# An attention stage whose four last normalizations move from ScalarE to VectorE, with three jobs put into other slots

## The chip, the cores and the metric

The kernel runs on one core of one Trainium2 chip. Its time is the device time of that core in microseconds, median of three executions. A core has TensorE (matrix products and transposes, into PSUM), VectorE, ScalarE and GpSimd (elementwise work, reductions), and SyncE, which issues the DMAs here. Each engine takes its instructions in program order and waits on semaphores for the others.

## The reference, cut to what matters

A decoder layer over 16 batches of 512 tokens with 256 channels. It has three parts, and each ends in a normalization over the channels: a gated long convolution with an MLP, self-attention of 16 heads with cross-attention to 64 context tokens, and a low-rank feed-forward. The change lies in the second part.

```python
x = _layernorm(x + _L0_attn_ref(x, ...), axis=-1)
x = _layernorm(x + _L0_xattn_ref(x, ctx_512, ...), axis=-1)
x = _layernorm(x + _L0_ffn_ref(x, ...), axis=-1)

def _layernorm(x, axis=-1, eps=1e-05):
    m = jnp.mean(x, axis=axis, keepdims=True)
    v = jnp.var(x, axis=axis, keepdims=True)
    return (x - m) / jnp.sqrt(v + eps)

def _L0_xattn_ref(x, cross_input, Wk, bk, ...):        # 16 heads of 16
    q, k, v = _heads(x @ Wq + bq), _heads(x @ Wk + bk), _heads(x @ Wv + bv)
    att = jnp.where(causal, q @ k.T * scale, -inf)
    y = softmax(att) @ v
    qc, kc, vc = _heads(x @ Wcq + bcq), _heads(cross_input @ Wck + bck), _heads(cross_input @ Wcv + bcv)
    y = y + softmax(qc @ kc.T * scale) @ vc
    return merge_heads(y) @ Wp + bp
```

## The kernel before

The kernel is a chain of stages with a barrier between them: `project`, `longconv`, `mlp`, `attend`, `ffn`. `attend` takes the span from 820 to about 2013 us. It works on one batch per iteration `b`, from -2 to 15, and an iteration has 44 slots, written out by hand in the table `SLOTS`. In a middle iteration four batches are in work at once: the projections of batch b+2 (`lead`), scores and context attention of batch b+1 (`front`), softmax weights and outputs of batch b, and the tail of batch b-1.

Every engine walks the same slots and takes from each what is its own. A name in the table is a job; all jobs share three PSUM banks `ps_j` in turn, in the order of the table, so a job waits until the job three names earlier has been read out. The jobs of which the prediction speaks:

- `t0 t1`: TensorE transposes the input of batch b+2 (four transposes), ScalarE copies the result to `x_hi`, VectorE subtracts for `x_lo` (L1598). `q0 k0 q1 k1` project from both; q0 waits for the reading out of t0 and t1. ScalarE writes a high part, VectorE the rest (L1612), ScalarE a middle part, GpSimd a low part (L1524).
- `y0 y1`: the same three steps for the attention output of batch b-1 (`yt_hi`, `yt_lo`, L1648); `p0 p1` project from it, and VectorE adds to `r` and takes the statistics.
- `s0` to `s7` are context scores. VectorE finds their maxima (L1631) and shifts them (`sd`, L1634), `w0` to `w7` transpose them and ScalarE takes the exponential (`ptc`, L1445).
- `n0` to `n3`: TensorE transposes the row maxima of a group of four heads (`mneg`, L1306), once all 11 scores of the group (44 in all) have their maxima. A DMA puts them beside the queries.

Besides the jobs, slot u holds the weights of unit u (L1357, exponential by ScalarE to `pt`, cut to the causal part by GpSimd, L1571) and score u (L1345, with its maximum by VectorE, L1708). Scores have two banks, so score u waits for maximum u-2. Every five slots come outputs (L1373), later their turning (L1381), and VectorE's division.

After p1 in slot 15, GpSimd computes the factor of the normalization and the shift `-mean * factor` in `ln_root` (slot 16), and ScalarE applies both, one quarter of `r` in each of slots 19 to 22 (L1468). SyncE then stores `r`. For the last batch this follows the loop.

Of the kernel before, what the change touches and what calls it, by code (L numbers as in the profile page):

```python
# [25 lines left out]
ALU = mybir.AluOpType  # L26
ACT = mybir.ActivationFunctionType
# [3 lines left out]
B, T, D = 16, 512, 256  # L31
# [13 lines left out]
def wait(eng, sem, value):  # L45

    if not isinstance(value, int) or value > 0:
        eng.wait_ge(sem, value)
# [620 lines left out]
def mlp(nc, x, x2_d, gw, xv_all, x1_d, early, c_ident, c_heads, w_qkcv, w_ctx, w_proj, b_qkc, b_ck, b_rows, ctx_t):  # L669

    with ExitStack() as ctx:
# [278 lines left out]
        def _(dve):  # L950
# [90 lines left out]

SLOTS = """c0 c1 kc v0,n3 v1 t0 t1 y0 y1 q0 s0 k0 s1 p0 s2 p1 s3,n0 q1 w0 k1 vc w1 w2 w3,o0 n1,s4 r0 o1 s5 r1
           s6 - s7 - - w4 w5 w6,o2 w7 r2,o3 n2 r3 - - -""".split()
SLOTS = [[j for j in names.split(",") if j != "-"] for names in SLOTS]
# [21 lines left out]
def attend(nc, x1_d, ctx_t, early, parts_d, x2_d,  # L1066
           fw, c_ident_f, w_u1, w_v1, b1, w_u2, w_v2, b2):

    with ExitStack() as ctx:
# [33 lines left out]
        bn, mv = n.sb("bn", [P, QT, 6]), n.sb("mv", [P, QT, 2])  # L1103
        shift = mv[:, :, 0]
        ps_j = [n.psum(f"ps_j{i}", [P, 512]) for i in range(BANKS)]
# [42 lines left out]
        def shown(job, b):  # L1148

            return not isinstance(b, int) or 0 <= of_batch(job, b) < B  # L1150
# [259 lines left out]
        def _(act):  # L1410
# [54 lines left out]

            def layernorm(b, q):
                act.wait_ge(lnr_set, 2 * b + 2)
                act.activation(r[:, q, :], r[:, q, :], ACT.Identity, bias=shift[:, q:q + 1], scale=lnr[:, q:q + 1]).then_inc(x2_set, 1)  # L1468

            def feed_high(k):  # L1470
# [4 lines left out]
            def step(b, par):  # L1475
                for u, jobs in slots(b):
# [12 lines left out]
                    if back(b) and u - LAG in LAST_UNIT[1::2]:  # L1489
                        copy_out(b, LAST_UNIT[1::2].index(u - LAG))  # L1490
                    if 0 <= u - P1_SLOT - 4 < QT and shown("p1", b):
                        layernorm(b - 1, u - P1_SLOT - 4)
            over_steps(act, step)
            for name in TAIL:
                job(name, B - 1)
            for q in range(QT):
                layernorm(B - 1, q)

        @block.gpsimd
        def _(pool):  # L1500
# [40 lines left out]
            def ln_root(b):  # L1541
                pool.wait_ge(aggr, QT * (b + 1))
                settle(pool, pool_settled)
                pool.tensor_scalar(lnv[:], mv[:, :, 1], 1.0, LN_EPS, ALU.mult, ALU.add).then_inc(lnv_set, 1)
                pool.tensor_scalar(shift, mv[:, :, 0], -1.0, 0.0, ALU.mult, ALU.add).then_inc(lnv_set, 1)
                pool.wait_ge(lnv_set, 2 * b + 2)
                wait(pool, x2_set, QT * b)
                pool.tensor_tensor(lnr[:], lnv[:], mhalf[:], ALU.pow).then_inc(lnr_set, 1)
                pool.wait_ge(lnr_set, 2 * b + 1)
                pool.tensor_tensor(shift, shift, lnr[:], ALU.mult).then_inc(lnr_set, 1)  # L1550

# [34 lines left out]
        def _(dve):  # L1586
# [3 lines left out]
            def job(name, b, npar):  # L1590
# [58 lines left out]
                elif kind == "p":  # L1649
# [4 lines left out]
                    if i == 1:  # L1654
                        dve.wait_ge(*clear("p0", b))
                        dve.wait_ge(*clear("p1", b))
                        wait(dve, x2_set, QT * b)
                        for q in range(QT):
                            dve.bn_stats(bn[:, q, :], r[:, q, :]).then_inc(stats, 1)
                        for q in range(QT):  # L1660
                            dve.wait_ge(stats, QT * b + q + 1)
                            settle(dve, dve_settled)
                            dve.bn_aggr(mv[:, q, :], bn[:, q, :]).then_inc(aggr, 1)

            def divide(b, par, g):
# [23 lines left out]
            def step(b, par):  # L1689
# [3 lines left out]
                for u, jobs in slots(b):  # L1693
# [6 lines left out]
                    if is_last(b) and u - 2 in FEED_SLOTS:  # L1700
                        feed_low(FEED_SLOTS.index(u - 2))
                    if shown("c0", b):
                        for s in SCORED_IN[u]:
# [7 lines left out]
            for name in TAIL:  # L1711
                job(name, B - 1, 1)


# [395 lines left out]
```

## Time and profile before

| | |
|---|---|
| median of 3 runs | 2234.18 us (2231.43 to 2234.66) |
| the profiled execution | 2231.43 us, its span 2229.7 us |
| TensorE busy | 2014.4 us, 90% |
| VectorE busy | 1459.4 us, 65% |
| ScalarE busy | 1197.0 us, 54% |
| GpSimd busy | 895.9 us, 40% |
| costliest group of VectorE | L1708, 704 maxima, 437.2 us |

Busy time is the time an engine spends on instructions, not counting waits. A stretch table gives it for a piece of the span; a list of waits says who was idle until whom; a timeline lists instructions in order of time with start and length, and consecutive equal ones are merged with their count. Matmuls are pipelined, so a matmul's row is longer than the distance to the next one's start.

### The profile page before, as it was taken

To read this page: it belongs to the slowest core of one execution; us is meant where nothing else is said; L and a number is where in the kernel's file an instruction comes from. 1 tells how busy PE (TensorE), PEld (TensorE's weight loads), DVE (VectorE), ACT (ScalarE), POOL (GpSimd) and SP (SyncE) were. 2 spreads that over 40 slices of the span, in tenths; PEclk is the share of its full clock that TensorE was granted. 3 is DMA by queue.
4 is the path that set the end of the run, shared out by engine and by line. 5 is a ranking of instruction groups with operands and counts; after the bars stand their busy time and mean duration, and the time that the engine had idled before them with its cause. 6 is when DMAs were issued, how large, how long until landed. Compare 5 with 4: busy or idle time off the path is not lost. (4 is left out here: it accounts for less than half of the span.)

```text
span 2229.7 us, 39687 instructions
## 1 busy us (share of the span) xinstructions
PE 2014.4 (90%) x12896; PEld 1407.7 (63%) x12960; DVE 1459.4 (65%) x2637; ACT 1197.0 (54%) x2377; POOL 895.9 (40%) x1340
## 2 busy tenths in 40 slices
PE   6886968999999966899999999999999999977997
PEld 4665857888888854565566655666666656534554
DVE  6897444444444335777777777777777877734776
ACT  6775233444544432455665656556565565555564
POOL 3443633555555531233334333443334433332232
PEclk9999988999999978999999999999999999998999
DMA  3343011222222115344343442434433344011222
GB/s 114 120 148 135 31 47 57 77 75 75 75 75 75 47 63 125 74 99 102 78 104 72 108 102 78 100 74 103 107 80 94 75 106 100 22 61 51 91 82 69
DMA packets 104639, 188.05 MB, mean 84 GB/s; under 512 B 27816, under 2 KB 77992, under 8 KB 98344
## 3 DMA queue, kind: packets, MB, share of 16 engines
q1 hardware_dynamic: 104488, 186.14, 31.1%
q8 instruction: 83, 1.36, 0.3%
q14 instruction: 68, 0.56, 0.1%
HBM read 110.23 MB, written 58.79 MB: 76 GB/s over the span
## 5 line engine op out<-in xcount | busy, mean ns | idle before, releaser
L1708 DVE TENSOR_REDUCE at_mneg<-at_ps_s 128x1 f32<-128x384 f32 (+3 forms) x704 | 437.2, 635 | 107.1 <-PE at_ps_s L1346 88.3
L1481 ACT ACTIVATE at_pt<-at_ps_w 128x512 f32<-128x512 f32 x640 | 377.4, 597 | 234.9 <-PE at_ps_w L1357 234.7
L1571 POOL TENSOR_SCALAR_AFFINE_SELECT at_pt<-at_pt 128x256 f32<-128x256 f32 (+1 forms) x640 | 231.8, 365 | 576.3 <-ACT at_pt L1481 573.4
L1345 PE MATMUL at_ps_s<-at_ks,at_qs 96*128 96x128 bf16 (+3 forms) x1024 | 258.8, 306 | 36.1 <-DVE at_mneg L1708 22.3
L1357 PE MATMUL at_ps_w<-at_qs,at_ks 97*128 97x512 bf16 (+3 forms) x1024 | 243.8, 300 | 8.8 <-ACT at_pt L1481 4.8
L1345 PEld LDWEIGHTS at_ps_s<-at_ks,at_qs 96*128 96x128 bf16 x1024 | 85.9, 99 | 225.8 <-DVE at_mneg L1708 140.6
L879 POOL TENSOR_TENSOR ml_m_lo<-ml_m,ml_m_hi 128x512 fp32r<-128x512 f32 x96 | 135.4, 1417 | 196.2 <-ACT ml_m_hi L794 196.0
L1373 PE MATMUL at_ps_o<-at_pt,at_val 128*32 128x512 f32 (+3 forms) x2048 | 166.8, 444 | 9.9 <-POOL at_pt L1571 9.8
L1346 PE MATMUL at_ps_s<-at_mask,at_ident 128*128 128x128 bf16 (+1 forms) x640 | 148.0, 231 | 0.0
L819 ACT ACTIVATE ml_gl<-ml_ps_g 128x512 f32<-128x512 f32 x96 | 56.6, 590 | 167.5 <-PE ml_ps_u L127 163.7
L1357 PEld LDWEIGHTS at_ps_w<-at_qs,at_ks 97*128 97x128 bf16 x1024 | 88.4, 98 | 61.5 <-ACT at_pt L1481 15.1
L1524 POOL TENSOR_TENSOR at_parts<-at_rest,at_parts 128x512 bf16<-128x512 f32 x64 | 74.3, 1162 | 121.7 <-ACT at_parts L1458 121.7
L125 PE MATMUL ml_ps_o<-gw_wd,ml_m_hi 128*128 128x256 f32 x384 | 109.6, 285 | 11.7 <-POOL ml_m_lo L879 6.6
L1003 DVE TENSOR_TENSOR ml_m<-ml_gl,ml_ps_u 128x512 f32<-128x512 f32 x80 | 54.6, 683 | 82.8 <-ACT ml_gl L819 82.6
L127 PE MATMUL ml_ps_o<-gw_wd,ml_m_hi 128*128 128x256 f32 x384 | 108.4, 282 | 0.0
L126 PE MATMUL ml_ps_o<-gw_wd,ml_m_lo 128*128 128x256 f32 x384 | 108.4, 282 | 0.0
L981 DVE TENSOR_TENSOR ml_r<-ml_ps_o,ml_xy 128x1024 f32<-128x1024 f32 x16 | 19.6, 1224 | 131.0 <-PE ml_ps_o L127 131.0
L380 ACT ACTIVATE pj_zc<-pj_ps_z,pj_tb,pj_tap 128x512 f32<-128x512 f32 x96 | 74.4, 779 | 49.1 <-PE pj_ps_z L127 48.9
L1631 DVE TENSOR_REDUCE at_mcneg<-at_ps_j 128x8 f32<-128x512 f32 x128 | 87.5, 684 | 16.4 <-PE at_ps_j L127 16.3
L1876 ACT ACTIVATE ff_hid<-ff_ps_h,fw_bias 128x512 f32<-128x512 f32 x128 | 79.2, 686 | 34.6 <-PE ff_ps_h L1808 33.2
L1634 DVE TENSOR_TENSOR at_sd<-at_ps_j,at_mcneg 128x512 f32<-128x512 f32 x128 | 88.5, 692 | 13.8 <-DVE at_mcneg L1631 0.9
L125 PE MATMUL at_ps_j<-at_x_hi,ea_w_hi 128*128 128x512 f32 x192 | 90.7, 473 | 6.6 <-DVE at_rest L1612 5.1
(250 smaller groups left out, 5566.7 us busy)
## 6 DMA issues: line engine op xcount, KB each, us to landing
parts_d<-at_parts SPq DMA_DIRECT2D x64, 384.0 KB, 2.5
at_ks<-parts_d SPq DMA_DIRECT2D x192, 128.0 KB, 7.9
at_qs<-parts_d SPq DMA_DIRECT2D x32, 384.0 KB, 5.8
pj_xin<-in_x SPq DMA_DIRECT2D x16, 512.0 KB, 5.1
gate_d<-pj_zc SPq DMA_DIRECT2D x16, 512.0 KB, 2.6
xv_all<-pj_turned_xv SPq DMA_DIRECT2D x16, 512.0 KB, 4.1
ml_turned_y<-xv_all SPq DMA_DIRECT2D x16, 512.0 KB, 3.5
ml_x<-gate_d SPq DMA_DIRECT2D x16, 512.0 KB, 4.3
```

Source lines behind the costliest of these rows:

```text
L125: pe.matmul(out, lh, rh, start=first and k == 0, stop=False)
L126: pe.matmul(out, ll, rh, start=False, stop=False)
L127: mm = pe.matmul(out, lh, rl, start=False, stop=last and k == n - 1)
L879: pool.tensor_tensor(m_lo[slot(k, par)][rows(k), :], m[k % 2][rows(k), :], m_hi[slot(k, par)][rows(k), :].bitcast(F32), ALU.subtract).then ...
L1345: pe.matmul(out[:, i, :], qs[par][0:ROWS, h, toks], ks[par][0:ROWS, h, 0:(qt + 1) * P], start=i == 0, stop=False)
L1346: pe.matmul(out[:, :, toks], ident16[:], mask16[:, 0:count, :], start=False, stop=True).then_inc(scored, 1)
L1357: mm = pe.matmul(bank[:, at0:at0 + T - kt * P], ks[par][:, h, kt * P:(kt + 1) * P], qs[par][:, h, kt * P:T], start=True, stop=True)
L1373: mm = pe.matmul(ps_o[j * VW:(j + 1) * VW, kt * P:T], val[par][:, kt, g * HG + j, :], pt[unit % RING][:, at0:at0 + T - kt * P], start=kt = ...
L1481: act.activation(pt[u % RING][:], ps_w[u % 2][:], ACT.Exp, scale=SCALE).then_inc(exped, 1)
L1571: pool.affine_select(out=diag, in_=diag, compare_op=ALU.is_ge, fill=0.0, base=0, pattern=pattern, channel_multiplier=-1).then_inc(cut, 1)
L1634: dve.tensor_tensor(sd[qt][:].rearrange("p (e s) -> p e s", s=CL), scored_c, top.unsqueeze(2).to_broadcast([P, HE, CL]), ALU.add).then_inc ...
L1708: dve.tensor_reduce(mneg[:, g, h0 % HG:h0 % HG + count, qt], view_score(ps_s[s % 2], qt, count), AX_X, ALU.max, negate=True).then_inc(maxe ...
```

## The change

VectorE applies the normalization as `(r - mean) * factor`, four instructions in slot 18 of the same iteration, and after the loop for the last batch. ScalarE's four instructions and GpSimd's two for the shift are gone. In the table, y0 and y1 go ahead of t0 and t1 in slots 5 to 8, and n2 goes from slot 39 to slot 33.

```diff
@@ -1039,8 +1039,8 @@
 LAG = 2
 
 
-SLOTS = """c0 c1 kc v0,n3 v1 t0 t1 y0 y1 q0 s0 k0 s1 p0 s2 p1 s3,n0 q1 w0 k1 vc w1 w2 w3,o0 n1,s4 r0 o1 s5 r1
-           s6 - s7 - - w4 w5 w6,o2 w7 r2,o3 n2 r3 - - -""".split()
+SLOTS = """c0 c1 kc v0,n3 v1 y0 y1 t0 t1 q0 s0 k0 s1 p0 s2 p1 s3,n0 q1 w0 k1 vc w1 w2 w3,o0 n1,s4 r0 o1 s5 r1
+           s6 - s7 - n2 w4 w5 w6,o2 w7 r2,o3 - r3 - - -""".split()
 SLOTS = [[j for j in names.split(",") if j != "-"] for names in SLOTS]
 JOBS = [j for names in SLOTS for j in names]
 BANKS = 3
@@ -1101,7 +1101,6 @@
         r = n.sb("r", [P, QT, D])
         mhalf, lnv, lnr = (n.sb(s, [P, QT]) for s in ("mhalf", "lnv", "lnr"))
         bn, mv = n.sb("bn", [P, QT, 6]), n.sb("mv", [P, QT, 2])
-        shift = mv[:, :, 0]
         ps_j = [n.psum(f"ps_j{i}", [P, 512]) for i in range(BANKS)]
         ps_o = n.psum("ps_o", [P, 512])
         ps_s = [n.psum(f"ps_s{i}", [P, 512]) for i in range(2)]
@@ -1463,10 +1462,6 @@
                 wait(act, out_turned, NG * b + g)
                 act.activation(so[:], ps_o[:], ACT.Copy).then_inc(out_copied, 1)
 
-            def layernorm(b, q):
-                act.wait_ge(lnr_set, 2 * b + 2)
-                act.activation(r[:, q, :], r[:, q, :], ACT.Identity, bias=shift[:, q:q + 1], scale=lnr[:, q:q + 1]).then_inc(x2_set, 1)
-
             def feed_high(k):
                 act.wait_ge(fw.par_loaded, 160)
                 hi, raw = ((fw.u1[0], fw.raw_u1[:].rearrange("p k a r -> p k (a r)")), (fw.v1[0], fw.raw_v1[:]), (fw.v2[0], fw.raw_v2[:]))[k]
@@ -1488,13 +1483,9 @@
                         feed_high(FEED_SLOTS.index(u))
                     if back(b) and u - LAG in LAST_UNIT[1::2]:
                         copy_out(b, LAST_UNIT[1::2].index(u - LAG))
-                    if 0 <= u - P1_SLOT - 4 < QT and shown("p1", b):
-                        layernorm(b - 1, u - P1_SLOT - 4)
             over_steps(act, step)
             for name in TAIL:
                 job(name, B - 1)
-            for q in range(QT):
-                layernorm(B - 1, q)
 
         @block.gpsimd
         def _(pool):
@@ -1542,12 +1533,9 @@
                 pool.wait_ge(aggr, QT * (b + 1))
                 settle(pool, pool_settled)
                 pool.tensor_scalar(lnv[:], mv[:, :, 1], 1.0, LN_EPS, ALU.mult, ALU.add).then_inc(lnv_set, 1)
-                pool.tensor_scalar(shift, mv[:, :, 0], -1.0, 0.0, ALU.mult, ALU.add).then_inc(lnv_set, 1)
-                pool.wait_ge(lnv_set, 2 * b + 2)
+                pool.wait_ge(lnv_set, b + 1)
                 wait(pool, x2_set, QT * b)
                 pool.tensor_tensor(lnr[:], lnv[:], mhalf[:], ALU.pow).then_inc(lnr_set, 1)
-                pool.wait_ge(lnr_set, 2 * b + 1)
-                pool.tensor_tensor(shift, shift, lnr[:], ALU.mult).then_inc(lnr_set, 1)
 
             def residual(b):
                 pool.wait_ge(res_loaded, 16 * (b + 1))
@@ -1654,13 +1642,19 @@
                     if i == 1:
                         dve.wait_ge(*clear("p0", b))
                         dve.wait_ge(*clear("p1", b))
-                        wait(dve, x2_set, QT * b)
+                        wait(dve, lnv_set, b)
                         for q in range(QT):
                             dve.bn_stats(bn[:, q, :], r[:, q, :]).then_inc(stats, 1)
                         for q in range(QT):
                             dve.wait_ge(stats, QT * b + q + 1)
                             settle(dve, dve_settled)
                             dve.bn_aggr(mv[:, q, :], bn[:, q, :]).then_inc(aggr, 1)
+
+            def layernorm(b):
+                dve.wait_ge(lnr_set, b + 1)
+                for q in range(QT):
+                    dve.tensor_scalar(r[:, q, :], r[:, q, :], mv[:, q, 0:1], lnr[:, q:q + 1],
+                                      ALU.subtract, ALU.mult).then_inc(x2_set, 1)
 
             def divide(b, par, g):
                 dve.wait_ge(out_turned, NG * b + g + 1)
@@ -1699,6 +1693,8 @@
                         divide(b, par, LAST_UNIT[1::2].index(u - 2 * LAG))
                     if is_last(b) and u - 2 in FEED_SLOTS:
                         feed_low(FEED_SLOTS.index(u - 2))
+                    if u == P1_SLOT + 3 and shown("p1", b):
+                        layernorm(b - 1)
                     if shown("c0", b):
                         for s in SCORED_IN[u]:
                             g, qt, h0, count = SCORES[s]
@@ -1710,6 +1706,7 @@
             over_steps(dve, step)
             for name in TAIL:
                 job(name, B - 1, 1)
+            layernorm(B - 1)
 
 
 FEED_SLOTS = [24, 28, 32]
```

The rows here show TensorE's instructions from slot 8's job to q0 in slot 9, before: y1 stands in slot 8 (`at_y`), and t1 is two jobs further up.

```order
L1357 MATMUL at_ps_w<-at_qs,at_ks 128x256 [waits at_exped]
L1357 MATMUL at_ps_w<-at_qs,at_ks 128x256
L1326 MATMUL at_ps_j<-ea_ident,at_y 128x128 [waits at_y_added,at_lead_clear0]
L1326 MATMUL at_ps_j<-ea_ident,at_y 128x128 x3
L1345 MATMUL at_ps_s<-at_ks,at_qs 128x512 [waits at_maxed]
L1346 MATMUL at_ps_s<-at_mask,at_ident 128x128
L1357 MATMUL at_ps_w<-at_qs,at_ks 128x256 [waits at_exped]
L1357 MATMUL at_ps_w<-at_qs,at_ks 128x256
L125 MATMUL at_ps_j<-at_x_hi,ea_w_hi_51 128x512 [waits at_lead_clear1,at_lead_clear0]
L126 MATMUL at_ps_j<-at_x_hi,ea_w_lo_56 128x512
```

And now, where t1 (`ea_xin`) stands there:

```order
L1356 MATMUL at_ps_w<-at_qs,at_ks 128x256 [waits at_exped]
L1356 MATMUL at_ps_w<-at_qs,at_ks 128x256
L1279 MATMUL at_ps_j<-ea_ident,ea_xin 128x128 [waits ea_x_loaded,at_tail_clear0]
L1279 MATMUL at_ps_j<-ea_ident,ea_xin 128x128 x3
L1344 MATMUL at_ps_s<-at_ks,at_qs 128x512 [waits at_maxed]
L1345 MATMUL at_ps_s<-at_mask,at_ident 128x128
L1356 MATMUL at_ps_w<-at_qs,at_ks 128x256 [waits at_exped]
L1356 MATMUL at_ps_w<-at_qs,at_ks 128x256
L125 MATMUL at_ps_j<-at_x_hi,ea_w_hi_51 128x512 [waits at_lead_clear2,at_lead_clear0,at_tail_clear1]
L126 MATMUL at_ps_j<-at_x_hi,ea_w_lo_56 128x512
```

So the transposes that q0 needs now stand one job ahead of it, with one score and one unit of weights between.

TensorE in slots 32 and 33 before, from score 32 to the weights of unit 34; `at_so` is the turning of the outputs:

```order
L1345 MATMUL at_ps_s<-at_ks,at_qs 128x512 [waits at_maxed]
L1346 MATMUL at_ps_s<-at_mask,at_ident 128x128
L1357 MATMUL at_ps_w<-at_qs,at_ks 128x512 [waits at_exped]
L1381 MATMUL at_ps_o<-ea_ident,at_so 128x128 [waits at_out_copied]
L1381 MATMUL at_ps_o<-ea_ident,at_so 128x128 x3
L1345 MATMUL at_ps_s<-at_ks,at_qs 128x128 [waits at_maxed]
L1345 MATMUL at_ps_s<-at_ks,at_qs 128x128 x3
L1346 MATMUL at_ps_s<-at_mask,at_ident 128x512
```

And now:

```order
L1344 MATMUL at_ps_s<-at_ks,at_qs 128x512 [waits at_maxed]
L1345 MATMUL at_ps_s<-at_mask,at_ident 128x128
L1356 MATMUL at_ps_w<-at_qs,at_ks 128x512 [waits at_exped]
L1305 MATMUL at_ps_j<-ea_ident,at_mneg 16x128 [waits at_maxed,at_front_clear2]
L1380 MATMUL at_ps_o<-ea_ident,at_so 128x128 [waits at_out_copied]
L1380 MATMUL at_ps_o<-ea_ident,at_so 128x128 x3
L1344 MATMUL at_ps_s<-at_ks,at_qs 128x128 [waits at_maxed]
L1344 MATMUL at_ps_s<-at_ks,at_qs 128x128 x3
L1345 MATMUL at_ps_s<-at_mask,at_ident 128x512
```

n2 (`at_mneg`) has come in between the weights of unit 33 and the turning, right behind score 32.

VectorE from slot 16's context scores to k1 in slot 19, now:

```order
L1619 TENSOR_REDUCE at_mcneg<-at_ps_j 128x8 [waits at_front_ready]
L1622 TENSOR_TENSOR at_sd<-at_ps_j,at_mcneg 128x512 [waits at_mc_set,at_front_ready]
L1704 TENSOR_REDUCE at_mneg<-at_ps_s 128x1 [waits at_scored]
L1600 SCALAR_TENSOR_TENSOR at_rest<-at_ps_j,ea_bias,at_parts 128x512 [waits at_q_low,at_q_high]
L1704 TENSOR_REDUCE at_mneg<-at_ps_s 128x1 [waits at_scored]
L1656 TENSOR_SCALAR at_r<-at_r,at_mv,at_lnr 128x256 [waits at_lnr_set]
L1656 TENSOR_SCALAR at_r<-at_r,at_mv,at_lnr 128x256 x3
L1704 TENSOR_REDUCE at_mneg<-at_ps_s 128x1 [waits at_scored]
L1600 SCALAR_TENSOR_TENSOR at_rest<-at_ps_j,ea_bias,at_parts 128x512 [waits at_q_low,at_q_high]
L1704 TENSOR_REDUCE at_mneg<-at_ps_s 128x1 [waits at_scored]
```

The four instructions that write `at_r` are new; without them the rows are those of before.

## Rows read from the trace of the kernel before

**Rows 1.** Stretch table: start:end, length, busy us (instructions) per engine, clock, DMA share, GB/s.

```profile
1401.00:1470.00 69.00, 66.73 (x507) 42.44 (x510) 53.70 (x106) 40.95 (x80) 27.23 (x54) 1.00 0.40 91
```

**Rows 2.** Waits of TensorE, 1000 to 1900 us: total us, times, longest.

```profile
PE at_ps_s L1345 <- DVE at_mneg L1708: 9.1, 26, 0.6
PE at_ps_j L125 <- ACT at_ptc L1445: 8.7, 13, 0.7
PE at_ps_j L1311 <- DVE at_sd L1634: 4.0, 13, 0.3
PE at_ps_o L1373 <- POOL at_pt L1571: 3.5, 13, 0.3
```

**Rows 3.** Timeline, TensorE and ScalarE, slots 6 to 9: start, length; brackets: idle before.

```profile
1408.98 0.60 PE L1280 MATMUL at_ps_j<-ea_ident,ea_xin 128*128 128x128 f32 x4
1410.80 0.60 PE L1326 MATMUL at_ps_j<-ea_ident,at_y 128*128 128x128 f32 x4
1411.93 0.48 PE L125 MATMUL at_ps_j<-at_x_hi,ea_w_hi 128*128 128x512 f32 x1
1411.58 0.65 ACT L1452 ACTIVATE at_yt_hi<-at_ps_j 128x512 fp32r<-128x512 f32 x1
```

**Rows 4.** Timeline of VectorE, slots 6 to 16.

```profile
1410.30 0.69 DVE L1598 TENSOR_TENSOR at_x_lo<-at_ps_j,at_x_hi 128x512 fp32r<-128x512 f32 x1 [0.78 <-ACT at_x_hi L1421]
...
1412.56 0.68 DVE L1648 TENSOR_TENSOR at_yt_lo<-at_ps_j,at_yt_hi 128x512 fp32r<-128x512 f32 x1
...
1414.35 0.75 DVE L1612 SCALAR_TENSOR_TENSOR at_rest<-at_ps_j,ea_bias,at_parts 128x512 f32<-128x512 f32 x1 [0.51 <-ACT at_parts L1434]
...
1429.44 0.69 DVE L1634 TENSOR_TENSOR at_sd<-at_ps_j,at_mcneg 128x512 f32<-128x512 f32 x1
```

**Rows 5.** Timeline of TensorE, slot 18, the context transposes w0.

```profile
1430.28 0.63 PE L1311 MATMUL at_ps_j<-ea_ident,at_sd 128*128 128x128 f32 x4 [0.31 <-DVE at_sd L1634]
```

**Rows 6.** Timeline of VectorE and TensorE, slots 31 to 33.

```profile
1454.09 1.28 DVE L1708 TENSOR_REDUCE at_mneg<-at_ps_s 128x1 f32<-128x512 f32 x2
1453.99 0.60 PE L1381 MATMUL at_ps_o<-ea_ident,at_so 128*128 128x128 f32 x4
1454.83 0.40 PE L1345 MATMUL at_ps_s<-at_ks,at_qs 96*128 96x128 bf16 x4 [0.24 <-DVE at_mneg L1708]
```

**Rows 7.** Timeline of TensorE and ScalarE, slots 23 and 24.

```profile
1440.36 0.27 PE L1306 MATMUL at_ps_j<-ea_ident,at_mneg 128*16 128x128 f32 x1
1441.30 0.50 PE L125 MATMUL at_ps_j<-at_km_hi,at_cq_hi 128*128 128x512 f32 x1 [0.66 <-ACT at_ptc L1445]
1440.61 0.63 ACT L1445 ACTIVATE at_ptc<-at_ps_j 128x512 f32<-128x512 f32 x1
```

**Rows 8.** Timeline of VectorE, TensorE and GpSimd, slots 17 to 20.

```profile
1431.17 1.15 DVE L1708 TENSOR_REDUCE at_mneg<-at_ps_s 128x1 f32<-128x384 f32 x2
1433.99 0.75 DVE L1612 SCALAR_TENSOR_TENSOR at_rest<-at_ps_j,ea_bias,at_parts 128x512 f32<-128x512 f32 x1 [1.67 <-ACT at_parts L1434]
1433.59 0.38 PE L1345 MATMUL at_ps_s<-at_ks,at_qs 96*128 96x512 bf16 x1
1432.01 1.16 POOL L1524 TENSOR_TENSOR at_parts<-at_rest,at_parts 128x512 bf16<-128x512 f32 x1 [1.31 <-ACT at_parts L1458]
1433.12 0.83 POOL L1571 TENSOR_SCALAR_AFFINE_SELECT at_pt<-at_pt 128x256 f32<-128x256 f32 x2
```

**Rows 9.** Timeline of VectorE and GpSimd, the last stage's normalization.

```profile
2045.41 3.06 DVE L1965 TENSOR_SCALAR ff_r<-ff_r,ff_mv,ff_lnr 128x256 f32<-128x256 f32 x4
2047.42 1.05 DVE L1965 TENSOR_SCALAR ff_r<-ff_r,ff_mv,ff_lnr 128x256 f32<-128x256 f32 x3
2044.99 2.36 POOL L1913 TENSOR_TENSOR ff_xb<-fw_xin,fw_bias 128x1024 f32<-128x1024 f32 x1
```

**Rows 10.** Timeline of ScalarE and GpSimd, end of the attention stage.

```profile
2010.40 2.07 ACT L1468 ACTIVATE at_r<-at_r,at_mv,at_lnr 128x256 f32<-128x256 f32 x4 [8.62 <-POOL at_mv L1550]
2010.17 0.20 POOL L1550 TENSOR_TENSOR at_mv<-at_mv,at_lnr 128x4 f32<-128x4 f32 x1
```

## The prediction

> **What bounds the kernel now.** I read the page's busy lines first (TensorE 90% of the span), then the stretch table for one iteration of the attention stage, then who TensorE waits for, then that iteration's instructions engine by engine. The stretch of 69 us [rows 1] is about one iteration (each wait of rows 2 comes 13 times in 900 us, so one takes about 70 us), and in it TensorE is busy 66.7 us at a granted clock of 1.00, VectorE 53.7, ScalarE 41.0 and GpSimd 27.2. So in the middle iterations TensorE sets the pace and the others matter only by when they hand something over. What TensorE still waits for there is small and comes at the same places each time [rows 2]: per iteration two waits of some 0.35 us for VectorE's maxima, one of 0.67 us for ScalarE's exponential of the context scores, one of 0.31 us for the shifted context scores and one of 0.27 us for GpSimd. Together that is 1.9 us, all that any edit could win there. The change has four parts that touch these handovers. I follow the iteration that begins near 1398 us.
>
> **Part 1: y0, y1 ahead of t0, t1 (slots 5 to 8).** All four jobs have one shape: four transposes on TensorE, a copy on ScalarE, a subtraction on VectorE. So the work of slots 5 to 8 stays, but the job in slot 8 is now t1, and slot 9's q0 waits for what VectorE makes of t1. Now, t1 is transposed in slot 6, its subtraction starts at 1410.30 and is over at 1410.99, and q0 starts at 1411.93 with 0.9 us to spare [rows 3, 4]. Afterwards t1 takes the place that y1 has: transposes at 1410.80, ScalarE's copy from 1411.58 to 1412.23, VectorE's subtraction from 1412.56 to 1413.25 [rows 3, 4]. A handover from VectorE to TensorE takes 0.15 us: the shifted scores end at 1429.44 + 0.69 = 1430.13 and the transposes that wait for them start at 1430.28 [rows 4, 5]. So q0 starts at 1413.40 instead of 1411.93, 1.47 us late. TensorE executes in order, so scores 9, weights 10 and s0 stand behind it. Does later slack give it back? VectorE stands idle before q0's own subtraction (0.51 us, [rows 4]) and waits for ScalarE, which waits for TensorE, so it is as late as TensorE afterwards. What the y jobs win by being early is nothing, as their reader p0 (slot 13) has no wait in rows 2. The q0 jobs with a front and a lead part are in 15 iterations (b = -1 to 13): 15 x 1.47 = **+22.1 us**. From below the bound is 15 x 1.0: ScalarE and VectorE, when free, need the 1.41 us that t1 shows from the end of its transposes (1408.98 + 0.60 = 1409.58) to 1410.99, which from 1411.40 gives 1412.81 and q0 at 1412.96. From above it is 15 x 1.6, if VectorE falls one handover further behind.
>
> **Part 2: n2 from slot 39 to slot 33.** n2 transposes group 2's row maxima and waits until VectorE has made all 33 maxima up to that of score 32. That score is computed in slot 32, straight ahead. VectorE makes the maxima 31 and 32 from 1454.09 to 1455.37 [rows 6]. TensorE comes to slot 33 with its turn of the outputs at 1453.99 and its scores 33 at 1454.83, which wait for maximum 31 alone [rows 6]. With n2 in front, n2 starts at 1455.37 + 0.15 = 1455.52, takes 0.11 (four transposes of 0.27 end 0.60 after they start, so they stand (0.60 - 0.27) / 3 = 0.11 apart, [rows 6, 7]), the turn takes 0.44, and the scores start at 1456.07: 1.24 us late. The 0.11 us won in slot 39 is not passed on, because TensorE then waits at the outputs of slot 41 for GpSimd (the 0.27 us of rows 2), whose work depends on slots before 39. Fifteen iterations (b = 0 to 14): 15 x 1.24 = **+18.6 us**. The early n2 lets the queue of SyncE place its row sooner and pass to the next load and to the stacking; the stacking still waits for slot 39's weights, and no row of rows 2 is a wait for a DMA, so this wins nothing. Bounds: 15 x 0.8 (n2 between the outputs' turn and VectorE, had VectorE been 0.4 us ahead) to 15 x 1.4.
>
> **Part 3: four normalizations from ScalarE (slots 19 to 22) to VectorE (slot 18).** VectorE is at slot 18 when maximum 17 is read out, near 1431.64 (maxima 17 and 18 take 1.15 us from 1431.17, the second of them 0.68, [rows 8]). The factor is there by then. Four tensor_scalar of 128x256 then stand ahead of maximum 18. The last stage has this instruction: unhindered, three take 1.05 us, which is 0.325 apart and 0.40 for the last [rows 9]. With that price maximum 18 ends at 1431.64 + 1.30 + 0.68 = 1433.62 and scores 20, which need it, start at 1433.77 instead of 1433.59 [rows 8]: 0.18 us. The rest hides in the 1.67 us that VectorE idles before it takes up k1 at 1433.99 [rows 8]. But rows 9 show the other price as well: four of them that start at 2045.41, while GpSimd's tensor_tensor runs from 2044.99 to 2047.35, take 3.06 us, and the second starts at 2047.42, just after GpSimd's end. The first stood still behind GpSimd.
>
> The Trainium skill says why (SBUF — State Buffer, Who interferes with whom): VectorE and GpSimd share one pair of ports as an exclusive lock, a VectorE instruction in a two-port mode and a GpSimd one exclude each other, and whichever comes second fully blocks. Rows 9 agree (2.0 us of standing for a 0.40 us instruction). By that rule the row's cheap price holds only where GpSimd is idle.
>
> In slot 18 GpSimd is not idle: q1's low part runs from 1432.01 for 1.16 us and two selections follow until 1433.95 [rows 8]. The first two normalizations (1431.64, 1431.97) fit ahead of it or just; the third waits for about 1433.2, the fourth behind one selection, so the block ends between 1433.7 and 1434.5, maximum 18 between 1434.3 and 1435.1, and scores 20 start 1.0 to 1.7 us late, of which I take 1.4. Thirteen iterations have q1 in this slot (b = 1 to 13): 13 x 1.4 = **+18.2 us**. Bounds: 13 x 0.18 = 2 (no blocking) to 13 x 1.9 = 25 (the second is caught as well).
>
> What ScalarE wins: its backlog in slots 19 to 24 shrinks by four entries of 0.5 us (four take 2.07 us in [rows 10]). The exponential w3 of slot 23 stands last in that backlog, starts at 1440.61, and s4 waits for it until 1441.30, 0.66 us [rows 7]. It can come up to 2 us sooner, three times what is needed, so the wait goes: 14 x 0.66 = **-9.2 us**. Nothing is late next there: VectorE waits for TensorE at s4 and again at s5. If k1's middle part comes 1 us later because VectorE does, TensorE is later by more.
>
> **Part 4: the ends.** After the last iteration the normalization is exposed: ScalarE's four take 2.07 us from 2010.40 [rows 10]; on VectorE with GpSimd idle 3 x 0.325 + 0.40 = 1.37, and two GpSimd instructions of 0.2 us like the one at 2010.17 [rows 10] fall out ahead: -1.1 us. In the last iteration, which is short and paced by ScalarE, GpSimd and TensorE in turn, four entries of ScalarE fall out: between 0 and -2.0, I take -1.5. Together **-2.6 us**.
>
> **Sum**, against the profiled execution: 2231.4 + 22.1 + 18.6 + 18.2 - 9.2 - 2.6 = 2278.5. That execution was the fastest of the three shown; the median is 2234.2, 2.7 us above. Between 2278.5 and 2281.2 I forecast **2279 us**, 2.0% slower.
>
> **Rivals.** (a) *The ports do not block in slot 18*, as the two engines only graze each other: part 3 costs 2 instead of 18, so 2279 - 16 = 2263 us. For it: rows 9 show blocking only by a long tensor_tensor. Against it: q1's low part is one too. By the skill's lock rule it would not come to this. (b) *The new waits replace old ones*: a TensorE held at q0 lets VectorE work off what it owes, and the later waits of rows 2 for VectorE (0.31 + 0.35 + 0.35 = 1.0 us) vanish: 14 us less, 2265. Against it: VectorE idles between q0 and w0 and again before s5, so no debt is carried there. (c) *Worse*: each normalization is caught apart, max 18 comes at 1435.5, k1's parts follow late and ScalarE's relief is used up: 25 instead of 18.2 and half of the 9.2 lost, 2291 us. (d) *Faster*: the mechanism is ScalarE's relief alone. It pays 9.2 + 2.6 = 11.8, giving 2222 against the median, if the copies of t1 and the maximum 32 are there in time, that is if the way from t1's transposes to VectorE's result is under 0.7 us and VectorE stands under one maximum behind TensorE at slot 33. Rows 4 show 1.4 us for the one and rows 6 show it more than two maxima behind. It decides for faster when parts 1 to 3 cost under 0.8 us an iteration together; I have 4.1.
>
> **How the numbers follow.** Forecast 0.6, (a) 0.17, (b) 0.1, (c) 0.1, (d) 0.03. The range runs from 2257, a little below (a) and (b), to 2290 and leaves out (d) and most of the tail of (c). Slower by over 0.2% (about what can be told from no change) has all but (d) and a sliver: 0.96; same 0.01; faster 0.03.
>
> **What would show it.** In the changed profile: a wait of about 1.5 us of TensorE for at_x_lo at the q0 projection, 15 times; a wait of about 1.2 us at n2's transposes for at_mneg; normalizations on VectorE whose mean is well over 0.40 us, with one near 1 us in each block, and a wait of over 1 us at scores 20; no wait for at_ptc; an iteration of 73 to 74 us instead of 70. If the iteration stays below 71 us, parts 1 and 2 are wrong; if the normalizations' mean is 0.40, (a) holds.

## The result and the profile after

| | before | after |
|---|---|---|
| median | 2234.42 us | 2276.04 us |
| ratio, 95% interval | | 1.0182 (1.0168 to 1.0198) |
| span of the profiled execution | 2229.7 us | 2275.8 us |
| one middle iteration of the attention stage | 70.15 us | 72.93 us |

The change is slower by 42 us (the medians), or 46 us (the two profiled spans). One of the four executions behind the changed kernel's median was disturbed (2898.13 us at a mean granted clock of 0.65); it stands in that median but not in the ratio, and its seven undisturbed executions have a median of 2273.64 us, 39 us above the kernel before.

An iteration is measured here from the first transposed context job (`kc`, slot 2) to the next one: 1402.15 to 1472.30 before, 1424.12 to 1497.05 after. The stretch table of the changed kernel over one such iteration (columns as in [rows 1]; the stretch is 73 us):

```profile
1424.10:1497.10 73.00, 68.20 (x516) 43.25 (x515) 56.60 (x110) 40.79 (x78) 26.74 (x52) 1.00 0.37 89
```

The clock is at full grant as in [rows 1], so the iteration is not longer because TensorE runs slower. TensorE is idle for 4.8 of the 73 us, where [rows 1] have 2.3 of 69. The list of TensorE's waits (1000 to 1930 us: total us, times, longest) says where:

```profile
PE at_ps_s L1344 <- DVE at_mneg L1704: 19.5, 27, 1.0
PE at_ps_j L1305 <- DVE at_mneg L1704: 17.9, 13, 1.4
PE at_ps_j L125 <- DVE at_x_lo L1586: 14.0, 12, 1.2
PE at_ps_j L1310 <- DVE at_sd L1622: 4.7, 13, 0.7
PE at_ps_o L1372 <- POOL at_pt L1559: 3.5, 13, 0.3
```

Against [rows 2], two waits are new (n2's transposes for a maximum, 17.9 us in 13 times; the projections for `at_x_lo`, 14.0 us in 12 records), scores wait 19.5 instead of 9.1 us for maxima, the waits for the shifted scores and for GpSimd are there as before, and the wait for `at_ptc` is gone.

The timeline of TensorE and VectorE around q0 in one iteration:

```profile
1432.77 0.60 PE L1279 MATMUL at_ps_j<-ea_ident,ea_xin 128*128 128x128 f32 x4
1434.53 0.68 DVE L1586 TENSOR_TENSOR at_x_lo<-at_ps_j,at_x_hi 128x512 fp32r<-128x512 f32 x1
1435.31 0.47 PE L125 MATMUL at_ps_j<-at_x_hi,ea_w_hi 128*128 128x512 f32 x1 [1.17 <-DVE at_x_lo L1586]
```

The first row is t1, now in slot 8; the second is VectorE's subtraction for it, which ends at 1435.21; q0 starts 0.10 us behind that, after 1.17 us of idle. In [rows 3] q0 started 1.13 us after the start of slot 8's transposes, here 2.54 us after: 1.41 us more.

The timeline of VectorE, GpSimd and TensorE around slot 18:

```profile
1455.00 2.50 DVE L1656 TENSOR_SCALAR at_r<-at_r,at_mv,at_lnr 128x256 f32<-128x256 f32 x4
1455.32 2.18 DVE L1656 TENSOR_SCALAR at_r<-at_r,at_mv,at_lnr 128x256 f32<-128x256 f32 x3
1456.60 0.90 DVE L1656 TENSOR_SCALAR at_r<-at_r,at_mv,at_lnr 128x256 f32<-128x256 f32 x2
1455.37 1.17 POOL L1515 TENSOR_TENSOR at_parts<-at_rest,at_parts 128x512 bf16<-128x512 f32 x1 [1.84 <-ACT at_parts L1457]
1456.48 0.87 POOL L1559 TENSOR_SCALAR_AFFINE_SELECT at_pt<-at_pt 128x256 f32<-128x256 f32 x2
1458.16 0.39 PE L1344 MATMUL at_ps_s<-at_ks,at_qs 96*128 96x512 bf16 x1 [1.05 <-DVE at_mneg L1704]
```

The first three rows are one block of four normalizations, told from its first, its second and its third. The four take 2.50 us. The second starts at 1455.32, the third at 1456.60, 0.06 us after GpSimd's low part of q1 ends (1456.54); the second lasts 1.36 us where a free one takes 0.40, as if it stood still while the low part ran. The third and fourth run beside GpSimd's selections and take 0.90 us, against 0.72 us where nothing is beside them. Scores 20 wait 1.05 us.

The timeline around n2 (slot 33, first two rows) and at slot 24 (last two rows, n1 and s4):

```profile
1477.62 1.28 DVE L1704 TENSOR_REDUCE at_mneg<-at_ps_s 128x1 f32<-128x512 f32 x2
1479.05 0.27 PE L1305 MATMUL at_ps_j<-ea_ident,at_mneg 128*16 128x128 f32 x1 [1.38 <-DVE at_mneg L1704]
1464.82 0.27 PE L1305 MATMUL at_ps_j<-ea_ident,at_mneg 128*16 128x128 f32 x1
1464.85 0.47 PE L125 MATMUL at_ps_j<-at_km_hi,at_cq_hi 128*128 128x512 f32 x1
```

Maximum 32 ends at 1478.90, n2 starts 0.15 us later. s4 starts 0.03 us after n1; in [rows 7] it took 0.94 us.

And the normalization of the last batch on VectorE (before: [rows 10]), 1.38 us instead of 2.07:

```profile
2055.73 1.38 DVE L1656 TENSOR_SCALAR at_r<-at_r,at_mv,at_lnr 128x256 f32<-128x256 f32 x4 [1.53 <-POOL at_lnr L1538]
```

### The profile page after: what moved, and what is told of

It is laid out like the page before. It is cut to its first block and busy times, and to the rows that moved or that the text cites. A ratio compares the mean times of both kernels' runs of the same rounds, so it can differ in the third digit from the quotient of the medians.

```text
span 2275.8 us, 39720 instructions
## 1 busy us (share of the span) xinstructions
PE 2026.0 (89%) x12960; PEld 1411.1 (62%) x12960; DVE 1494.9 (66%) x2701; ACT 1174.4 (52%) x2313; POOL 889.2 (39%) x1308
## 3 DMA queue, kind: packets, MB, share of 16 engines
q8 instruction: 83, 1.36, 0.3%
## 5 line engine op out<-in xcount | busy, mean ns | idle before, releaser
L1345 PE MATMUL at_ps_s<-at_mask,at_ident 128*128 128x128 bf16 (+2 forms) x704 | 173.5, 246 | 0.0
L125 PE MATMUL pj_ps_z<-pj_x_hi,pj_w_hi 128*128 128x512 f32 x192 | 80.8, 421 | 15.0 <-DVE pj_x_lo L482 15.0
```

What stands on the lines that cost most here:

```text
L125: pe.matmul(out, lh, rh, start=first and k == 0, stop=False)
L1345: pe.matmul(out[:, :, toks], ident16[:], mask16[:, 0:count, :], start=False, stop=True).then_inc(scored, 1)
```

## The experiments

Each kernel was run beside the kernel before on the same chip; that had a median of 2234.1 us in the first set of four, 2235.1 in the second and 2236.6 in the last. An iteration is measured from `kc` to `kc` in the middle of the stage.

### The parts of the change alone

**Normalization alone.** The edit is the whole change without the two edits of the table:

```diff
-SLOTS = """c0 c1 kc v0,n3 v1 y0 y1 t0 t1 q0 ... s6 - s7 - n2 w4 ... r2,o3 - r3 - - -"""
+SLOTS = """c0 c1 kc v0,n3 v1 t0 t1 y0 y1 q0 ... s6 - s7 - - w4 ... r2,o3 n2 r3 - - -"""
```

> The table of before, with the four normalizations on VectorE in slot 18. Theory (each part costs by itself, and the costs add): the iteration takes 1.1 us more at scores 20 (VectorE's block is held up behind GpSimd's low part of q1) and 0.9 us less at s4 (ScalarE's backlog is gone), so 13 x 1.1 - 14 x 0.9 and about 2 less at the ends: within 4 us of before, at 2232 (2229 to 2238), with a wait of TensorE of 1.0 us for at_mneg, 13 times, and none for at_ptc. Rival 1 (the ports do not matter, the normalizations' own length does): a block of 1.4 us and 2220. Rival 2 (the new waits only replace old ones, so the parts do not add): the sum of the three parts run alone is far from the 42 us of the whole change.

Measured: 2237.99 us, ratio 1.0015 (1.0005 to 1.0026), iteration 70.30 us. The timeline of VectorE and TensorE:

```profile
1433.92 2.50 DVE L1656 TENSOR_SCALAR at_r<-at_r,at_mv,at_lnr 128x256 f32<-128x256 f32 x4
1437.08 0.39 PE L1344 MATMUL at_ps_s<-at_ks,at_qs 96*128 96x512 bf16 x1 [1.05 <-DVE at_mneg L1704]
```

The block is again 2.50 us and scores 20 wait 1.05 us. No wait for `at_ptc` is left. So in an iteration the move to VectorE is a loss and a gain of nearly the same size. Of the net 3.9 us in time, 13 x 0.15 = 2 us come from the middle iterations. Rival 1 (2220) is out.

**The order of y and t alone**, on the kernel before:

```diff
-c0 c1 kc v0,n3 v1 t0 t1 y0 y1 q0
+c0 c1 kc v0,n3 v1 y0 y1 t0 t1 q0
```

> Only y0, y1 ahead of t0, t1; normalization still on ScalarE. Theory: TensorE waits at q0 for at_x_lo, which makes each iteration 1.4 us longer, 15 iterations: 2234 + 21 = 2255 (2252 to 2259). The wait for at_ptc of 0.67 us stays. Rival 2 (the stall lets VectorE catch up): the later waits for at_sd and at_mneg shrink and the time is under 2245.

Measured: 2253.03 us, ratio 1.0089 (1.0071 to 1.0107), iteration 71.55 us, 1.40 more. TensorE's waits:

```profile
PE at_ps_j L125 <- DVE at_x_lo L1598: 14.3, 12, 1.4
PE at_ps_s L1345 <- DVE at_mneg L1708: 10.2, 27, 1.0
PE at_ps_j L125 <- ACT at_ptc L1445: 8.6, 13, 0.7
PE at_ps_j L1311 <- DVE at_sd L1634: 4.0, 13, 0.3
```

In the middle iterations the three waits that were there before (0.67, 0.35 and 0.31 us each) are unchanged in size, so the new one replaces none of them. In the first two iterations the cost is small: `kc` to `kc` is 59.99 instead of 59.63 us and 66.84 instead of 66.45, as VectorE is late there anyway. In the second of them the scores just ahead of q0 wait 0.98 us for a maximum in the kernel before; here that wait is gone and q0 waits 1.31 us, so in this one iteration the new wait did replace an old one.

**n2 in slot 33 alone:**

```diff
-s6 - s7 - - w4 w5 w6,o2 w7 r2,o3 n2 r3 - - -
+s6 - s7 - n2 w4 w5 w6,o2 w7 r2,o3 - r3 - - -
```

> Only n2 in slot 33 instead of 39. Theory: TensorE waits 1.4 us at n2's transposes for maximum 32, of which 0.24 us was waited before at scores 33, so each iteration is 1.2 us longer: 15 or 16 x 1.2 = 18 to 19, 2253 (2250 to 2256). Rival 2: other waits for at_mneg shrink by as much, and the time is under 2243. Rival 3 (the DMA of the row maxima comes earlier and helps the next iteration): under 2250 with some wait for a DMA gone.

Measured: 2255.70 us, ratio 1.0093 (1.0068 to 1.0118), iteration 71.37 us, 1.22 more. The group of waits at n2, and the row of n2 in the first iteration (b = -1):

```profile
PE at_ps_j L1306 <- DVE at_mneg L1708: 18.4, 13, 1.7
901.53 0.37 PE L1306 MATMUL at_ps_j<-ea_ident,at_mneg 128*16 128x128 f32 x1 [2.23 <-DVE at_mneg L1708]
```

In the first iteration, which has no softmax weights to compute, TensorE is further ahead of VectorE and n2 waits 2.23 us. That iteration is 62.63 us long instead of 59.63, but the 3.0 us are not n2's alone, as the granted clock differs. Stretch tables of it in the kernel before, in this one, and in the one with the normalization alone, which has no normalization in this iteration and so does what the kernel before does:

```profile
854.84:914.47 59.63, 48.53 (x274) 31.02 (x277) 45.53 (x82) 18.92 (x34) 9.73 (x11) 0.94 0.43 93
854.63:917.26 62.63, 51.37 (x278) 32.82 (x277) 45.74 (x82) 18.78 (x34) 9.74 (x11) 0.90 0.50 100
853.57:915.43 61.86, 51.38 (x277) 32.69 (x277) 45.75 (x82) 18.64 (x34) 9.72 (x11) 0.90 0.43 87
```

At a clock of 0.90 n2 costs 62.63 - 61.86 = 0.8 us here. No wait for a DMA goes away, since there was none. The wait of 0.25 us at scores 33 is gone, because n2 ahead of them waits for a later maximum; the listed 1.4 us at n2 and the cost of 1.22 us differ by this and by n2's own 0.11 us.

**Both edits of the table, without the normalization:**

```diff
-SLOTS = """c0 c1 kc v0,n3 v1 t0 t1 y0 y1 q0 ... s6 - s7 - - w4 ... r2,o3 n2 r3 - - -"""
+SLOTS = """c0 c1 kc v0,n3 v1 y0 y1 t0 t1 q0 ... s6 - s7 - n2 w4 ... r2,o3 - r3 - - -"""
```

> Both edits of the table, normalization still on ScalarE. Theory (the costs add): 2234 + 21 + 19 = 2274 (2270 to 2278), iteration near 72.8 us, both new waits at full length and the wait for at_ptc of 0.67 us still there; then the move to VectorE alone is worth about nothing in the change. Rival 2 (not additive): under 2268.

Measured: 2272.25 us, ratio 1.0177 (1.0157 to 1.0196), iteration 72.77 us.

```profile
PE at_ps_j L1306 <- DVE at_mneg L1708: 18.2, 13, 1.7
PE at_ps_j L125 <- DVE at_x_lo L1598: 14.0, 12, 1.2
PE at_ps_j L125 <- ACT at_ptc L1445: 8.6, 13, 0.7
```

Both new waits are as long as in the whole change (18.2 and 14.0 us here). In a middle iteration the parts add to within 0.01 us: 0.15 + 1.40 + 1.22 = 2.77, measured 2.78; for the two table edits 1.40 + 1.22 = 2.62, measured 2.62. In time, 3.9 + 18.9 + 21.6 = 44.4 us against 42 measured. This second sum says less, since the clock at the two ends of the stage differs from trace to trace (see the first iteration above and the last one below) and puts some us into it.

### Does GpSimd hold up the normalizations?

**The low part of q1 one slot later**, on the changed kernel:

```diff
-                        if name[0] in "qk" and name != "kc":
+                        if name[0] in "qk" and name not in ("kc", "q1"):
                             low_part(name, b + 2)
+                    if u == P1_SLOT + 3 and shown("q1", b):
+                        low_part("q1", b + 2)
```

> The changed kernel, but GpSimd takes the low part of q1 behind its selection of slot 18 instead of ahead of it; all work stays. Theory (a normalization on VectorE stands still while GpSimd's tensor_tensor runs): no normalization lies beside a tensor_tensor any more, the block takes 1.4 to 1.8 us instead of 2.50, none lasts near 1.36 us, the wait at scores 20 falls from 1.05 to 0.2 to 0.5 us, and 13 x 0.6 to 0.9 come off: 2276 - 10 = 2266 (2262 to 2270). Rival 1 (the block is long by its own length or by the order of VectorE): no change, 2276. A selection of GpSimd beside a normalization: if it blocked as well, one would last 0.7 us or more.

Measured: 2261.51 us, a little below the expected range, ratio to the kernel before 1.0122 (1.0101 to 1.0143), iteration 71.90 us, 1.03 less than the changed kernel. The timelines of VectorE and GpSimd and the group of waits for maxima:

```profile
1448.50 1.48 DVE L1658 TENSOR_SCALAR at_r<-at_r,at_mv,at_lnr 128x256 f32<-128x256 f32 x4
1449.81 1.19 POOL L1515 TENSOR_TENSOR at_parts<-at_rest,at_parts 128x512 bf16<-128x512 f32 x1
PE at_ps_s L1344 <- DVE at_mneg L1706: 5.8, 14, 0.4
```

The same four instructions at the same place take 1.48 us instead of 2.50, and the longest of all 64 is 0.52 us instead of 1.36. Only when GpSimd's tensor_tensor runs was changed. The wait at scores 20 is gone; of the scores' waits for maxima one of 0.4 us an iteration is left, which the changed kernel has too. The block's cost is therefore GpSimd's instruction and not the block's own length. The iteration gained 1.03 us instead of the expected 0.6 to 0.9, because the wait at scores 20 went completely.

**One normalization in each of slots 20 to 23**, table of before:

```diff
-                    if u == P1_SLOT + 3 and shown("p1", b):
-                        layernorm(b - 1)
+                    if 0 <= u - P1_SLOT - 5 < QT and shown("p1", b):
+                        layernorm(b - 1, (u - P1_SLOT - 5,))
```

> The table of before, with the normalizations on VectorE, one in each of slots 20 to 23, where VectorE has idle time and GpSimd runs only short selections. Theory: nothing is added at scores 20, and the 0.9 us at s4 is won: iteration near 69.2 us, 2234 - 13 - 2 = 2219 (2216 to 2224), no wait for at_ptc. Rival 1 (the gain at s4 was that of an earlier VectorE and not of ScalarE's backlog): the wait for at_ptc stays or another of as much appears, 2232 to 2236.

Measured: 2228.96 us, ratio 0.9970 (0.9955 to 0.9984), iteration 69.76 us. It is faster than before, but by 6 us where 15 were expected. The timeline of slot 20:

```profile
1435.58 0.91 DVE L1656 TENSOR_SCALAR at_r<-at_r,at_mv,at_lnr 128x256 f32<-128x256 f32 x1
1435.18 1.16 POOL L1515 TENSOR_TENSOR at_parts<-at_rest,at_parts 128x512 bf16<-128x512 f32 x1 [1.54 <-ACT at_parts L1457]
1437.36 0.38 PE L1344 MATMUL at_ps_s<-at_ks,at_qs 96*128 96x128 bf16 x4 [0.52 <-DVE at_mneg L1704]
```

The first of the four (0.91 us) meets GpSimd's low part of k1 (1435.18 to 1436.34) and ends only after it, and scores 22 wait 0.52 us for the maximum behind it. The slots had been chosen by VectorE's gaps and not by GpSimd's.

**All four in slot 22**, where the low part of k1 is over:

```diff
-                    if u == P1_SLOT + 3 and shown("p1", b):
+                    if u == P1_SLOT + 7 and shown("p1", b):
                         layernorm(b - 1)
```

> The table of before, with the four normalizations on VectorE together in slot 22, ahead of maximum 22. GpSimd's low part of k1 is over there and VectorE stands idle on both sides. Theory: block of 1.4 to 1.7 us, none near 0.9, no wait of TensorE at scores 20 or 22, wait for at_ptc gone: iteration 69.2 to 69.3 us, 14 x 0.9 = 12.5 and about 2 at the ends off: 2220 (2217 to 2224). Rival (0.5 us of the one-per-slot run came from VectorE's added length and not from the block beside GpSimd's low part): a wait of 0.3 to 0.5 us for at_mneg at scores 22 to 24, iteration 69.6 or more, 2227 and above.

Measured: 2221.71 us, ratio 0.9938 (0.9920 to 0.9955), iteration 69.10 us, 1.05 less than before. Timelines of VectorE and GpSimd, and TensorE's waits:

```profile
1429.07 1.38 DVE L1656 TENSOR_SCALAR at_r<-at_r,at_mv,at_lnr 128x256 f32<-128x256 f32 x4
1429.82 0.46 POOL L1559 TENSOR_SCALAR_AFFINE_SELECT at_pt<-at_pt 128x128 f32<-128x128 f32 x1 [0.86 <-ACT at_pt L1476]
PE at_ps_s L1344 <- DVE at_mneg L1704: 11.2, 31, 0.7
PE at_ps_j L1310 <- DVE at_sd L1622: 5.5, 14, 0.9
PE at_ps_o L1372 <- POOL at_pt L1559: 3.6, 13, 0.3
```

The block is at its unhindered 1.38 us, and the scores' waits for maxima are back near [rows 2]. So ScalarE's relief is worth 1.05 us an iteration when the block costs nothing. A maximum that runs wholly beside the low part of k1 (slot 20, 0.69 us) is as long as the others, so not every instruction of VectorE is held by a tensor_tensor of GpSimd. The second row shows the other side: a selection of GpSimd that starts inside the block takes 0.46 us instead of 0.29.

### How the cost of a move depends on the distance

**t1 in slot 7 instead of 8** (order y0 t0 t1 y1), on the kernel before:

```diff
-c0 c1 kc v0,n3 v1 t0 t1 y0 y1 q0
+c0 c1 kc v0,n3 v1 y0 t0 t1 y1 q0
```

> The kernel before with the order y0 t0 t1 y1 in slots 5 to 8: t1 one slot ahead of where the change has it. Theory (q0 waits for t1's way over ScalarE and VectorE, so the cost falls by a slot's length per slot): VectorE's result for t1 is there at 1412.05 by the times of before, q0 starts 0.2 to 0.3 us late instead of 1.4, 15 x 0.27 = 4 us: 2238 (2235 to 2242). Rival (the cost comes from moving y ahead, not from t1's distance to q0): half of the full cost or more, 2244 or above.

Measured: 2238.54 us, ratio 1.0017 (1.0006 to 1.0028), iteration 70.41 us: 0.26 us more, where 0.27 was worked out. Slots 6, 7 and 8 cost 0, 0.26 and 1.40 us.

**n2 in slot 34 instead of 33**, same turn of the banks as in the change:

```diff
-s6 - s7 - - w4 w5 w6,o2 w7 r2,o3 n2 r3 - - -
+s6 - s7 - - n2,w4 w5 w6,o2 w7 r2,o3 - r3 - - -
```

> The kernel before with n2 in slot 34, one slot behind where the change has it; banks as in the change. Theory (n2 waits for maximum 32 alone): by the times of before TensorE comes there at 1455.50 and maximum 32 is handed over at 1455.52, so next to nothing is waited; n2's own 0.11 us is not won back in slot 39: 15 x 0.1 to 0.2, 2236 (2234 to 2239). Rival (the cost comes from the other banks that jobs get by the move, or from GpSimd's end): near 2253, as with slot 33.

Measured: 2236.72 us, ratio 1.0016 (1.0001 to 1.0030), iteration 70.32 us: 0.17 us more instead of 1.22. The banks that the other jobs get are those of the change, so they cost no more than that 0.17.

### A version that beats both

**The block in slot 22, and GpSimd's residual in slot 31 instead of 37:**

```diff
-                    if u == P1_SLOT + 3 and shown("p1", b):
+                    if u == P1_SLOT + 7 and shown("p1", b):
                         layernorm(b - 1)
...
-                    if u == NU - 3 and back(b):
+                    if u == NU - 9 and back(b):
                         residual(b)
```

> As the run with the block in slot 22, and GpSimd adds the bias to r (2.36 us) in slot 31 instead of 37, in a gap between two selections. Theory: TensorE's last wait for at_pt, 0.27 us at the outputs of slot 41, goes and n2's 0.11 us does not come into it: 14 x 0.3 to 0.4 = 4 to 5 further off, 2216 (2212 to 2220). Rival (the selections of slots 32 and 33 come late behind it and hold the outputs of slot 35): wait for at_pt of 0.3 us or more at another place, 2220 or above.

Measured: 2216.42 us, ratio 0.9913 (0.9893 to 0.9934), iteration 68.95 us. Timeline of GpSimd and TensorE's waits:

```profile
1443.31 2.36 POOL L1542 TENSOR_TENSOR at_r<-at_r,ea_brow 128x1024 f32<-128x1024 f32 x1
1445.79 0.29 POOL L1559 TENSOR_SCALAR_AFFINE_SELECT at_pt<-at_pt 128x128 f32<-128x128 f32 x1
PE at_ps_s L1344 <- DVE at_mneg L1704: 11.2, 31, 0.7
PE at_ps_j L1310 <- DVE at_sd L1622: 5.5, 14, 0.9
```

The residual (2.36 us) fits between the selections of slots 31 and 32, and the wait for `at_pt` of [rows 2] is gone. The iteration is 0.15 us shorter than with the block alone, not the 0.3 to 0.4 expected. The time fell by the expected 5 us, but only 13 x 0.15 = 2 of them are the middle iterations'; in the two traces the last iteration takes 57.9 instead of 60.3 us, which is within its scatter as described below.

## Why the prediction was right, and where its steps missed

The forecast was 2279 us, measured 2276; in spans +47.1 was worked out and +46.1 came. This agreement is better than the steps behind it, and in part luck: 8.0 us too many in the middle iterations stand against 7.0 too few elsewhere. From `kc` to `kc`:

| stretch | worked out | measured |
|---|---|---|
| the 13 middle iterations | +44.9 | +36.9 |
| the first two (b = -1, 0) | +4.2 | +5.4 |
| b = 14 to the end of the stage | -2.0 | +2.9 |
| before and after the stage's iterations | 0 | +0.9 |

**Part 1 (q0 waits for t1): the step held, its size nearly.** 1.47 us was worked out, 1.40 measured alone. The handover took 0.10 us instead of the 0.15 read from [rows 5]. The count was wrong: the cost stands in 13 iterations; in b = -1 and 0 it is 0.4 us, as VectorE is the later one there anyway. 22.1 us was forecast; 18.9 came, in time and by the iterations (13 x 1.40 + 0.36 + 0.39).

**Part 2 (n2 waits for maximum 32): held.** 1.24 against 1.22 us. I left out the iteration b = -1, where n2 costs 0.8 us at equal clock (0.9 by the two runs with y0 and y1 ahead, 60.88 against 59.99 at 0.94). 18.6 was forecast; by the iterations it is about 19, and the 21.6 us in time hold some us of a lower clock (0.90 instead of 0.94 in b = -1, 0.97 instead of 1.00 in b = 14).

**Part 3, the block in slot 18: the mechanism held, the term was too large and its detail wrong.** I took 1.4 us for the lateness at scores 20. Against the run with the block in slot 22 the way from n0 to n1 is 1.22 us longer (14.12 against 12.90). The rows of n0 and n1 are, in this order, those of the kernel before (n0; n1 is in [rows 7]), of the changed kernel (n0; n1 is shown above), and of the run with the block in slot 22 (both):

```profile
1427.34 0.27 PE L1306 MATMUL at_ps_j<-ea_ident,at_mneg 128*16 128x128 f32 x1
1450.70 0.27 PE L1305 MATMUL at_ps_j<-ea_ident,at_mneg 128*16 128x128 f32 x1
1419.15 0.27 PE L1305 MATMUL at_ps_j<-ea_ident,at_mneg 128*16 128x128 f32 x1
1432.05 0.27 PE L1305 MATMUL at_ps_j<-ea_ident,at_mneg 128*16 128x128 f32 x1
```

I expected the first two to pass, the third to be caught and the fourth to wait behind a selection. In fact the second was caught, the last two hardly were (0.90 us for two, where 0.72 is free), and scores 20 are 1.2 us late, inside the 1.0 to 1.7 that I gave. I had put 1.9 us on the case that the second is caught. In b = 14, which I left out, the block costs 0.86 us, although q1 is not there and each of the four takes its free 0.41 us. The trace of the changed kernel, the kernel with the low part moved and the one in slot 20 all say the same: an instruction of this kind that meets a running tensor_tensor of GpSimd ends only 0.15 us after it. By the lock rule of the Trainium skill (SBUF — State Buffer, Who interferes with whom) the one that comes second fully blocks, and for the tensor_tensor the traces agree (0.06 us between GpSimd's end and the next start). In two points they do not bear the rule out. Beside the short selections the loss was only 0.1 to 0.2 us on either side. And the second normalization, which stood, has its start on record 0.05 us ahead of the tensor_tensor (1455.32 and 1455.37), so the recorded starts do not tell who comes second. The rule is stated for a VectorE instruction in a two-port mode; in which mode this one runs, and so whether the ports are the reason, no run here shows. That the tensor_tensor is the cause, the run with the low part moved does show.

**Part 3, ScalarE's relief: right place, too small.** I counted only the listed wait of 0.66 us at s4. The way from n1 to s4 fell by 0.91 us (0.94 to 0.03). The difference of 0.25 us is a matter of the list: it counts idle time from the modelled end of n1's row, 0.27 us behind its start, and without the wait s4's row starts 0.03 us behind n1's start. With the block in slot 22 the way from n0 to n1 is also 0.12 us shorter than before (12.90 against 13.02), for a reason that no run here shows, and the whole iteration is 1.05 us shorter. The count was wrong too: the wait for `at_ptc` comes 13 times and not 14, as b = 14 has none. Forecast 9.2 us, 13 x 1.05 = 13.7 by the run in slot 22. The two errors in size, the block too dear (18.2 against 13 x 1.22 = 15.9) and the relief too small, both made the forecast too slow.

**Part 4, the ends: not borne out.** The last batch's normalization and what follows are 1.24 us shorter (from the statistics to the next stage's first transposes 5.63 before, 4.39 after), as worked out (1.1). But the rest of the last two iterations did not get shorter. Iteration b = 14 takes 2.5 us more from `kc` to the n3 behind it (64.80 against 62.30, both at a clock of 1.00), and the runs of the parts give this too: 1.24 by n2, 0.86 by the block and 0.41 by the order of y and t. In the last iteration the 1.24 us won at the end are used up by 1.6 more before it, at a clock of 0.80 instead of 0.86 (rows below). That the four entries of ScalarE are worth 1.5 us there, as I took, is not borne out and was not separated from the clock.

**The rivals.** That the two engines do not hold each other up in slot 18 (2263 us) is out: the run in which the tensor_tensor was moved away came to 2261.5 and shows what that world looks like. That the new waits replace old ones (2265) is out for the middle iterations: the parts add, and the old waits kept their size, but for the 0.24 us at scores 33, which the wait at n2 took over and which the 1.24 us had allowed for. It holds in b = 0 alone, for 0.98 us. The worse case did not come. Of the signs, the iteration came out at 72.93 us, just under the 73 to 74 that I named. The faster one needed parts 1 to 3 under 0.8 us an iteration; they cost 3.8 (1.40 + 1.22 + 1.22) against a relief of 1.05.

## What to carry to other kernels

Where the engine that sets the pace takes jobs in a hand-written order, give the job that feeds its next one the full length of its way over the other engines, and no less: here 1.4 us of way fitted into two slots and cost nothing, one slot less cost 0.26 us and two less 1.40 us in every iteration. When elementwise work moves from ScalarE to VectorE, look for a gap that VectorE and GpSimd have together: the same four instructions cost 1.2 us in slot 18, 0.7 spread over slots 20 to 23 and nothing that shows in slot 22. The list of waits does not say what a wait is worth: one of 0.66 us that went gave 0.91 between two starts, one of 0.27 us gave 0.15 an iteration. Measure from one instruction's start to the next one's.

## What the runs showed that I had not expected

The last iteration, where TensorE stops often for ScalarE and GpSimd, runs at a granted clock that differs from kernel to kernel without a pattern in the code. From its n3 to the first transposes of the last stage, stretch tables (start:end, length, busy us of TensorE, weight loads, VectorE, ScalarE, GpSimd, clock, DMA share, GB/s) of the kernel before:

```profile
1955.37:2013.55 58.18, 36.10 (x270) 18.18 (x270) 16.50 (x40) 29.59 (x58) 20.32 (x49) 0.86 0.14 48
```

of the changed kernel:

```profile
1999.64:2058.19 58.55, 38.45 (x270) 20.80 (x270) 19.53 (x48) 25.85 (x50) 19.73 (x45) 0.80 0.12 42
```

of both table edits:

```profile
1991.41:2049.46 58.05, 36.10 (x269) 17.98 (x270) 16.50 (x40) 29.68 (x58) 20.39 (x49) 0.86 0.12 43
```

and of the one with t1 in slot 7:

```profile
1956.87:2018.98 62.11, 38.31 (x270) 19.50 (x270) 16.58 (x40) 29.79 (x58) 20.32 (x49) 0.82 0.13 45
```

Its work is that of the kernel before, but the stretch is 3.9 us longer at 0.82 instead of 0.86, with TensorE busy 38.3 us for the same 270 matmuls instead of 36.1. With n2 in slot 34, which leaves the last iteration's jobs in their slots, it takes 61.6 us at 0.77. Such differences are of the order of the scatter between executions: those of the kernel before go from 2229 us at a mean granted clock of 0.971 to 2242 at 0.963. So the length of a middle iteration, where the clock is at 1.00, tells small effects apart and the time of a whole execution does not.
